# Smaller id loads, sums placed straight into the dots' operand, paired dots in the first tile, and layers one section earlier

**Profile.** How to read it: one execution, slowest core, us unless ns; L and a number is a source line. 1 busy time by engine, 2 the same in 40 slices (tenths; PEclk the granted TensorE clock), 3 DMA queues, 4 the chain that set the end, 5 groups by cost and what they waited for, 6 DMA issues and landing times.

```text
span 153.9 us, 7001 instructions
## 1 busy us (share of the span) xinstructions
PE 137.9 (90%) x3142; PEld 115.6 (75%) x3142; DVE 57.5 (37%) x133; ACT 79.0 (51%) x187; POOL 101.7 (66%) x110
## 2 busy tenths in 40 slices
PE   5878899999999969967799999999997899959984
PEld 5656688888888847756679986789885789947773
DVE  0383998877887420211021221111221022211343
ACT  3627598788878294774241569141579113113200
POOL 4777777777777777777777777777777777710000
DMA  2899999997534997333334333333333333420000
GB/s 92 255 332 380 351 328 307 386 320 237 158 102 121 345 392 242 108 106 105 108 108 113 108 111 112 113 111 109 109 106 105 103 111 102 112 67 4 4 4 7
DMA packets 10496, 24.99 MB, mean 162 GB/s; under 512 B 3041, under 2 KB 3297, under 8 KB 10210
## 3 DMA queue, kind: packets, MB, share of 16 engines
q0 software_dynamic: 4992, 13.64, 28.9%
q1 hardware_dynamic: 5474, 10.90, 20.7%
HBM read 24.53 MB, written 0.00 MB: 159 GB/s over the span
## 4 chain that ended last, share of the span: by engine, by line
PE 75%; DMA 9%; issue 6%; ACT 4%; SPq 3%; DVE 1%; POOL 1%; ACTq 0%; DVEq 0%
PE h_ps L394 15%; PE turned_ps L289 14%; PE dots_ps L339 13%; PE laid_ps L308 13%; PE dots_ps L308 9%; DMA picks_sb<-picks 6%; PE laid_ps L382 5%; DMA x<-tables,rows_sb 3%; ACT xt L593 2%; PE dots_ps L349 2%; SPq L225 2%; ACT xt L549 2%; POOL x L275 1%; PE turned_ps L394 1%; PE dots_ps L394 0%
## 5 line engine op out<-in xcount | busy, mean ns | idle before, releaser
L275 POOL DMA_INDIRECT x<-tables,rows_sb x104 | 101.0, 971 | 32.7 <-issue 27.7
L549 ACT COPY xt<-turned_ps 128x256 f32<-128x256 f32 x90 | 28.3, 382 | 40.1 <-PE turned_ps L289 39.9
L289 PE MATMUL turned_ps<-ident,x 128*128 128x128 f32 x208 | 31.1, 280 | 3.2 <-ACT xt L549 1.6
L339 PE MATMUL dots_ps<-xt 128*32 128x32 f32 x1792 | 25.7, 200 | 4.0 <-issue 3.7
L289 PEld LDWEIGHTS turned_ps<-ident,x 128*128 128x128 f32 x208 | 23.0, 141 | 7.4 <-ACT xt L549 4.3
L339 PEld LDWEIGHTS dots_ps<-xt 128*32 128x32 f32 x1792 | 20.8, 110 | 10.3 <-issue 8.8
L634 DVE TENSOR_SCALAR hot<-picks_sb,row_of_sb 128x512 fp32r<-128x512 int16 x48 | 22.9, 504 | 11.1 <-PE laid_ps L308 3.1
L658 DVE COPY_PREDICATED pairs<-kept_sb,dots_ps 128x256 f32<-128x256 int32 (+2 forms) x17 | 7.4, 436 | 44.3 <-PE dots_ps L339 39.7
L573 ACT CAST high<-loads 128x512 fp32r<-128x512 f32 x24 | 15.0, 626 | 9.4 <-DMA loads<-picked 8.8
L641 DVE TENSOR_TENSOR low<-h_ps,high 128x512 fp32r<-128x512 f32 x24 | 16.3, 679 | 0.4 <-ACT h_ps L577 0.4
L394 PE MATMUL h_ps<-z,loads 128*128 128x128 f32 (+1 forms) x176 | 15.7, 257 | 0.6 <-issue 0.6
(11 more groups left out here) (44 smaller groups left out, 86.5 us busy)
## 6 DMA issues: line engine op xcount, KB each, us to landing
loads<-picked SPq DMA_DIRECT2D x24, 256.0 KB, 7.1
x<-tables,rows_sb POOLq DMA_INDIRECT x104, 3.2
pairs<-zeros SPq DMA_DIRECT2D x2, 512.0 KB, 6.5
dense_sb<-dense SPq DMA_DIRECT2D x1, 1024.0 KB, 5.0
loads<-w SPq DMA_DIRECT2D x1, 1024.0 KB
picks_sb<-picks SPq DMA_DIRECT2D x1, 640.0 KB, 9.8
loads<-w SPq DMA_DIRECT2D x1, 512.0 KB
picks_sb<-picks SPq DMA_DIRECT2D x1, 128.0 KB, 3.7
```

The lines of the kernel that those rows point to most:

```text
L275: nc.gpsimd.indirect_dma_start(x[:, g % X_SLOTS, :], None, tables, bass.IndirectOffsetOnAxis(rows_sb[:, g:g + 1], 0)).then_inc(gathered[g ...
L289: last_one = nc.tensor.transpose(turned_ps[i % 2][:, to:to + P], x[:, g % X_SLOTS, h * P:(h + 1) * P], ident[:, UPPER:])
L339: last_one = nc.tensor.matmul(dots_ps[b % 2][u * wide:(u + 1) * wide, g * wide:(g + 1) * wide], ins, ins, start=(h == 0), stop=(h == HALVE ...
L549: return nc.scalar.copy(xt[:, :, begin:begin + BLOCK, o * QUAD:(o + 1) * QUAD], source.rearrange("p (h s f) -> p h s f", h=HALVES, f=QUAD))
```

**Old kernel.**

| | before |
|---|---|
| time, median of 3 (lowest to highest) | 156.29 us (155.57 to 159.15) |
| profiled execution: time, span | 155.75 us, 153.9 us |
| PE busy | 137.9 us (90%), 3142 matmuls |
| POOL (GpSimd) busy | 101.7 us (66%), 104 gathers |
| ACT (ScalarE) busy, DVE (VectorE) busy | 79.0 us (51%), 57.5 us (37%) |
| granted TensorE clock | 1.00 in every stretch |
| PE busy in 0 to 20, 20 to 55, 55 to 60 us | 15.92, 35.00, 3.30 us |
| PE busy in 60 to 80, 80 to 120, 120 to 154 us | 16.26, 38.10, 29.31 us |

**Computes.**

```python
e = jnp.stack([tbl_0[ids[:, 0]], ..., tbl_31[ids[:, 31]]], axis=1)   # 512 x 32 x 256
dots = jnp.einsum('bnd,bmd->bnm', x, x)
z = dots[:, iu, ju]                                                  # 512 x 496, pairs i < j
h = jnp.concatenate([z, dense_ctx], axis=1)                          # 512 x 512
h = jnp.maximum(h @ W_top1 + b_top1, 0.0)                            # 512 wide
h = jnp.maximum(h @ W_top2 + b_top2, 0.0)                            # 256 wide
y = h @ W_top3
```

**Patch.** The ids of the picked tables are loaded one field at a time, each after the parts of the field before. The second load of row numbers goes out behind the fourth part instead of the third, and VectorE adds the bases after the fourth part instead of the first. The dense input and the zeros of `pairs` go out during the parts, and the zeros are twice as many. For the first quarter of the samples ScalarE copies the sums straight from PSUM into `xt`, per picked table, so that the two copies of five tables after the parts are gone. The dots of the first tile (blocks 0 to 3) take two samples in one matmul of 64 columns, and the mask keeps the two diagonal squares. The layout of tile t now stands at the end of the block after it, layer 1 in the next block, in pieces, layer 2 in the one behind, and so for the third tile too; in blocks whose number leaves 1 or 2 by 4 (beyond block 4), one turn instead of two stands ahead of the first half of the dots.

```diff
 BLOCK_GROUPS = BLOCK // GROUP
-DUO = 1
...
 FIRST_BLOCK = tuple(sum(TILE_BLOCKS[:t]) for t in range(TILES + 1))
...
 LATER_PIECES = 4
...
+                sp.dma_start(picks_sb[:, t, :], picks[:, t * SAMPLES:(t + 1) * SAMPLES].to_broadcast([P, SAMPLES])
+                             ).then_inc(picks_loaded[t], 16)
 
             first = 2 * FIRST_GATHERS
             sp.dma_start(rows_in[:, 0:first], rows[:, 0:first]).then_inc(rows_loaded[0], 16)
             load_part(0)
-            load_picks(0, 1)
+            load_picks(0)
             sp.dma_start(row_of_sb[:, :], row_of).then_inc(row_of_loaded, 16)
-            load_part(1)
-            load_part(2)
-            sp.dma_start(rows_in[:, first:], rows[:, first:]).then_inc(rows_loaded[1], 16)
-            for i in range(3, n_parts):
+            for i in range(1, n_parts):
                 load_part(i)
-                if i == PART_SLOTS - 1:
-                    load_picks(1, N_PICKED)
+                if i == PARTS - 1:
+                    sp.dma_start(rows_in[:, first:], rows[:, first:]).then_inc(rows_loaded[1], 16)
+                if i % PARTS == PARTS - 1 and i < n_parts - 1:
+                    load_picks(i // PARTS + 1)
+                if i == n_parts // 2:
                     sp.dma_start(kept_sb[:, :], kept).then_inc(kept_loaded, 16)
-                if i == n_parts // 2:
                     for to in range(2):
                         sp.dma_start(pairs[to][:, :, :].rearrange("p f g -> p (f g)"),
                                      zeros.to_broadcast([P, DUO * FIELDS * TILE_GROUPS])).then_inc(pairs_zeroed[to], 16)
+                if i == n_parts * 3 // 4:
+                    sp.dma_start(dense_sb[:, :], dense).then_inc(dense_loaded, 16)
 
             sp.wait_ge(staged, n_parts)
...
 
-                    pe.wait_ge(picked_ready, HALVES * (t - 1))
+                    pe.wait_ge(picked_ready, PICK_COPIES * (t - 1))
...
+                        if N_PICKED % 2:
+
+                            pe.wait_ge(picked_ready, PICK_COPIES * (N_PICKED - 1) + 1)
                     if b >= 2:
 
                         pe.wait_ge(pairs_ready, b - 1)
                 groups = range(half * BLOCK_GROUPS // 2, (half + 1) * BLOCK_GROUPS // 2)
-                if TILE_OF[b] == last:
+                if TILE_OF[b] not in PAIRED:
                     for g in groups:
                         last_one = group_dots(b, g, dots_ps[b % 2])
...
-            def layers_piece(b, half):
-
-                for t in range(last - 2):
+            def layers_piece(b, place):
+
+                for t in range(last - 1):
                     behind = b - FIRST_BLOCK[t + 1]
-                    if behind == 1 and half == 0:
+                    if behind == 0 and place == 2:
                         lay_out(t)
-                    if behind == 2:
-                        for n in range(half * n1 // 2, (half + 1) * n1 // 2):
-                            layer1(t, n)
-                    if behind == 3:
-                        layer2(t, half, all_chunks)
-                    if behind == 4 and half == 0:
+                    if behind == 1:
+                        layer1(t, place)
+                        if place == 2:
+                            layer1(t, n1 - 1)
+                    if behind == 2 and place < n2:
+                        layer2(t, place, all_chunks)
+                    if behind == 3 and place == 0:
                         layer3(t)
-                if b == BLOCKS - 3:
-                    if half == 0:
-                        lay_out(last - 2)
-                    else:
-                        for n in range(n1):
-                            layer1(last - 2, n)
-                if b == BLOCKS - 2:
-                    layer2(last - 2, half, all_chunks)
-                    if half == 1:
-                        lay_out(last - 1)
-                        layer3(last - 2)
+                if b == BLOCKS - 2 and place == 2:
+                    lay_out(last - 1)
+                    layer3(last - 2)
 
 
             for b in range(BLOCKS - 1):
-                turn_next(b)
                 more = turn_next(b)
+                if b <= TILE_BLOCKS[0] or b % TILE_BLOCKS[0] in (0, 3):
+
+                    more = more and turn_next(b)
                 for half in range(2):
                     if b > 0:
                         dots(b - 1, half)
-                        layers_piece(b, half)
+                    layers_piece(b, half)
                     more = more and turn_next(b)
                 while more:
                     more = turn_next(b)
+                layers_piece(b, 2)
 
...
-                nc.scalar.copy(later[:, h, t, :], picked_ps[t % 2][h][:, :]).then_inc(picked_ready, 1)
-
-            def copy_later(quarter, h, first, end, begin, samples):
-
-                act.wait_ge(picked_ready, HALVES * end if end < N_PICKED else HALVES * N_PICKED - 1)
-                if end == N_PICKED:
-                    act.wait_ge(last_picked_ready, 1)
+                nc.scalar.copy(later[:, h, t, P:], picked_ps[t % 2][h][:, P:]).then_inc(picked_ready, 1)
+
+            def copy_later(quarter, h, begin, samples):
+
+                act.wait_ge(picked_ready, PICK_COPIES * (N_PICKED - 1) + 1)
+                act.wait_ge(last_picked_ready, 1)
                 if quarter * QUARTER_BLOCKS >= RING:
 
                     act.wait_ge(dots_done, (quarter + 1) * QUARTER_BLOCKS - RING)
                 begin += quarter * P
                 to = begin % RING_SAMPLES
-                return nc.scalar.copy(xt[:, h, to:to + samples, len(FETCHED) + first:len(FETCHED) + end],
-                                      later[:, h, first:end, begin:begin + samples].rearrange("p t s -> p s t"))
+                return nc.scalar.copy(xt[:, h, to:to + samples, len(FETCHED):],
+                                      later[:, h, :, begin:begin + samples].rearrange("p t s -> p s t"))
 
             for part in range(SPLIT_SLOTS):
...
                     split_high(part + SPLIT_SLOTS)
                 if part % PARTS == PARTS - 1:
                     if part < n_parts - 1:
+                        t = part // PARTS
                         for h in range(HALVES):
-                            copy_picked(part // PARTS, h)
+                            copy_picked(t, h)
+
+                        for h in range(HALVES):
+                            nc.scalar.copy(xt[:, h, 0:P, len(FETCHED) + t], picked_ps[t % 2][h][:, 0:P]
+                                           ).then_inc(picked_ready, 1)
                 if part in EARLY_PARTS:
                     copy_turned(copied)
                     copied += 1
 
-            for h in range(HALVES):
-                copy_later(0, h, 0, N_PICKED - 1, 0, P)
             act.wait_ge(hot_used, N_PICKED * CHUNKS)
             sums = picked_ps[(N_PICKED - 1) % 2][0]
...
+                        copy_later(quarter, h, half * P // 2, P // 2).then_inc(later_ready, 1)
 
         @block.vector
...
             for part in range(n_parts):
                 for at in range(PART_CHUNKS):
                     one_hot(part * PART_CHUNKS + at)
                 split_low(part)
-                if part == 0:
+                if part == PARTS - 1:
                     add_base(1, FIRST_GATHERS, GATHERS)
 
...
             dve.wait_ge(weights_loaded, 16 * weight_dmas)
-            for b in range(1, BLOCKS - 2):
-                for t in range(last - 1):
-                    if b == FIRST_BLOCK[t + 1] + 1:
-                        add_dense(t)
-                    if b == FIRST_BLOCK[t + 1] + 4:
+            for b in range(1, BLOCKS - 1):
+                for t in range(last - 2):
+                    if b == FIRST_BLOCK[t + 1] + 3:
                         store_y(t)
                 keep_pairs(b - 1)
-                for t in range(last - 2):
+                for t in range(last - 1):
+                    if b == FIRST_BLOCK[t + 1]:
+                        add_dense(t)
+                    if b == FIRST_BLOCK[t + 1] + 1:
+                        relu1(t)
                     if b == FIRST_BLOCK[t + 1] + 2:
-                        relu1(t)
-                    if b == FIRST_BLOCK[t + 1] + 3:
                         relu2(t)
-            relu1(last - 2)
-            keep_pairs(BLOCKS - 3)
-            relu2(last - 2)
             add_dense(last - 1)
             store_y(last - 2)
             keep_pairs(BLOCKS - 2)
```

More of the change, by code:

```diff
@@ L64 @@
 BLOCK_GROUPS = BLOCK // GROUP
-DUO = 1
+DUO = 2
 UPPER = FIELDS // 2
@@ L72 @@
 TILES = len(TILE_BLOCKS)
+PAIRED = (0,)
 FIRST_BLOCK = tuple(sum(TILE_BLOCKS[:t]) for t in range(TILES + 1))
@@ L81 @@
 RING_SAMPLES = RING * BLOCK
+PICK_COPIES = 2 * HALVES
 LATER_PIECES = 4
@@ L146, in build @@
         rows_loaded = [sem(f"rows_loaded{i}") for i in range(2)]
-        picks_loaded = [sem(f"picks_loaded{i}") for i in range(2)]
+        picks_loaded = [sem(f"picks_loaded{i}") for i in range(N_PICKED)]
```

(19 more changed lines are left out.)

**Estimate beforehand.** The prediction took TensorE's work behind its last gather wait, until 119.86 us, to bound the end. Moved layout and earlier block 13 made 4.1 us; with returning waits and uncertain idle, it took 4.2: 156.3 to 152.1 us, range 150.0 to 154.2.

**Outcome.** Faster: a run takes 1.4% less time than it did.

Over 20 executions each, the changed kernel takes 155.56 us (153.67 to 158.29) and the kernel before 157.92 us (155.57 to 159.15): a ratio of 0.986 with an interval of 0.981 to 0.991. That is 1.4% faster where 2.7% was forecast. The median of three for the kernel before, 156.29 us, lay low in its spread. The traces don't show the whole gain: the page before is of an execution of 155.75 us, close to the shortest of its kernel, so the spans to compare are 153.9 us before and 155.0 and 153.4 us after. What counts for the gain is the ratio; the traces show where time goes.

What follows compares the result with a forecast made beforehand.

Steps and rivals of the forecast that it cites:

- whatever is won before that point only makes TensorE wait longer there: At TensorE's gather wait until 119.86 us: early savings, perhaps 5 to 8 us, pay little by themselves.
- the two readings: Old order put back: either gives back about 4.1 of 4.2 us, or stays within 1 us of the changed kernel.
- 2.7 us sooner: Block 13's work starts when gather 87 is there instead of gather 89, less 0.4 us for a turn falling behind.
- the sum: Behind the last gather wait: 4.1 us from layout and block 13, less 0.5 for gather waits; 3.6 to 5.1, taken 4.2.
- 1.54 us of it: TensorE's idle issue at 136.84 us, which may go or stay.
- the late terms of the sum: Behind the gather wait: layout of 1.81 us moved ahead, block 13 started 2.7 us sooner, less 0.4 and 0.5 us.
- The way to slower that the prediction named: Second row-number load 10 us late for the gather at 18.81 us: end at about 158 us; slower had chance 0.05.

**Why the prediction was wrong, and where it was right.**

**The main cause of the gain.** TensorE is early by the time it gets out of the first tile, and the new order of the layers lets that reach the end. Its first dots start at 55.85 us for 58.97, and paired they no longer starve: its idle time between 56 and 80 us falls from 5.44 to 0.25 us. With the pairs taken out of the changed kernel that idle time was 4.07 us and the ratio to the kernel before 0.999 (0.992 to 1.005), for 0.986 with them: the gain hangs on the early part. The pairs need the rest as well: the kernel before with the pairs alone was at 1.004 (0.998 to 1.010), with a new wait of 1.98 us for a gather until 118.27 us.

**The step that failed first: "whatever is won before that point only makes TensorE wait longer there".** The prediction took the wait for a gather at 119.86 us as fixed, so that only what moved behind it counted. In the old order that holds in the main. With the pairs alone the wait grew from 1.40 to 1.98 us and the time stayed level; 0.8 us of the early time did get past the wait (dots at 119.63 us for 120.47) and went again in a layout of 3.30 us for 1.96 at a granted clock of 0.50. In the new order TensorE turns gathers 86 and 87 at 119.66 us, 2.5 us after they landed, and waits for no gather behind the picked tables. The start of its late work is then set by TensorE itself, and time won early counts. The ratio with the old order put back alone, 0.990 (0.980 to 1.000), doesn't part the two readings; what speaks for this one is that run's trace, with 2.7 us of waits for gathers, and the run with the pairs alone. This error by itself makes a forecast too small. The forecast was too large, and that comes from the next two steps.

**The step that made the gain too large: "2.7 us sooner", for the start of block 13 (the fourteenth block of 32 samples) when gather 87 is there.** 117.2 us was forecast; 119.66 us came, and 120.46 us in the second trace. The start wasn't free. In the kernel before TensorE was through with the work ahead of its wait at 118.46 us (119.86 less 1.40), the turn of gathers 86 and 87 (0.6 us) in it. With the layout of 1.81 us added ahead of that turn, it needed about 2.5 us of early time to start it at 117.2 us; this is an estimate from these rows. So the sum used the very time that the step above had put at nothing. The early time was there, 3.1 us at the first dots, but 2.11 us went in two stops ahead of the turn, until 112.78 and until 116.64 us (2.69 us in the second trace).

**The idle issue was mis-sized.** The prediction let 1.54 us of it go or stay. From 110 us on to the end of block 14's dots it was 5.65 us in the first trace of the changed kernel and 3.89 us in the second. It comes in the middle of runs of equal matmuls, 126 or 127 matmuls after the one before (28+8+64+4+22, 42+4+64+4+12 and 52+8+4+63). The instruction queue moves packets of 16 KB (23 packets, 0.38 MB), and these follow the same beat: they started at 110.0 to 110.5, 114.0 to 114.5, 118.0 to 118.5 and 122.5 to 123.0 us, and the stops ended 2.0 to 2.8 us later each, at 112.78, 116.64, 120.83 and 125.04 us. The new order leaves blocks 11 and 12 with turns, dots, four short matmuls of the last layer and a layout, and no long matmuls of layers 1 and 2 between them, so TensorE is through with what it has before the 3.9 to 4.2 us are over that lie between the ends of such stops. With 640 matmuls fewer (the dots of four tiles paired), the idle issue behind the parts was 1.7 us, for 5.7 in the shorter trace of the changed kernel; TensorE was busy 4.4 us longer, and the time was level at 155.69 us. That the stops are waits for the next block of instructions is inferred from this pattern; the profile names no releaser for them. The Trainium skill, "Runtime: NRT & Kernel Launch", section "Instruction fetch mechanics", has blocks of 16 KiB, 256 instructions each, fetched by the sequencer's own queue, and calls the cost of crossing one "mostly hidden". The trace agrees on the size (16 KB to a packet), and differs on the cost if the stops are such crossings: in matmuls of 32 columns up to 1.92 us of it shows.

**The loads that the prediction didn't price.** The six small tables are loaded in 24 parts, and the change puts 2 MB more among these loads: the zeros are 2 MB for 1 MB, and the dense input (1 MB) is new there. ScalarE then waits 5.90 us for a part until 30.82 us, TensorE idles 1.65 us between 30 and 34 us, and of the 2.7 us by which the second picked table starts sooner (13.30 for 15.99 us) the end of the parts keeps 0.5 us. With the dense input behind the parts, and mask and zeros ahead of the last part, the kernel took 153.39 us, a ratio of 0.974 (0.964 to 0.983), for 0.986 (0.981 to 0.991) of the changed kernel. Where these loads stand is therefore the main cause of the missing gain: about 1.9 us, where 2.1 us lie between the measured ratio of 0.986 and the forecast 0.973 (0.013 of 157.92 us). The intervals just touch, so the size is loose. In that run the turn of gathers 86 and 87 came at 117.47 us, behind a gather wait of 0.26 us, with the layout ahead of it at 115.26 us, and the first layer matmul behind block 14's dots started at 135.44 us, for 138.56 in the kernel before: 3.1 us sooner, where the sum said 3.6 to 5.1. So the late terms of the sum are mostly there once TensorE is early enough. By which way the loads act isn't parted: the first dots started 2.2 us sooner than in the second trace of the changed kernel, and the idle issue behind the parts was 2.0 us shorter as well (3.7 for 5.7 us). Mask, zeros and dense input were moved together, and 1 MB of the zeros and the mask had stood among the parts before the change too; which of them crowds the parts most stays open.

**The time before.** The forecast of 152.1 us stood on 156.29 us, the median of three. Twenty executions gave 157.92 us. The forecast ratio of 0.973 against 0.986 is the fairer measure of the miss, and it is a miss as well: half of the forecast gain came.

**What held.** The gathers weren't delayed by the later load of row numbers: the thirteenth starts at 19.00 us for 18.81, and the bases were added at 10.87 us. The way to slower that the prediction named, row numbers that come too late, had 8 us to spare. GpSimd's pace of 1.25 us stayed, and the last gather left the end free. The tail behind the last turn, forecast as unchanged, is a little longer: 10.2 and 9.9 us in the two traces, for 9.5 before, with a wait for VectorE ahead of the last matmuls of 0.59 and 0.58 us for 0.23.

**What to carry to other kernels.**

When a wait for a supplier shows up near the end, first ask whether the changed order still has that wait: if not, time won at the start can reach the end. Price every load that a diff moves into a busy stretch, even when it is a side effect: here 3 MB in the middle of the parts, 2 MB of them new, cost about 1.9 us at the end, and most of the head start that the smaller id loads gave was gone by the end of the parts. And with long rows of very short matmuls count instructions besides columns; fewer, wider matmuls paid in the first tile, where TensorE idled on issue for 3.4 us, and in the other tiles they cost as much as they brought.

**What the hardware showed that was not expected.**

TensorE stops for 0.2 to 1.9 us inside uniform rows of 128x32 matmuls, about every 127 matmuls, and how long differs between executions of one program: 7.8 and 5.7 us of idle issue in two traces, with spans of 155.0 and 153.4 us. An idle stretch can also cost twice. In the kernel before with the pairs alone, TensorE waited 1.98 us for a gather, had a granted clock of 0.50 from 120 to 122 us (1.2 GHz of 2.4), and a layout took 3.30 us for 1.96. With the old order put back into the changed kernel, three waits of 2.7 us in all were followed by 0.50 from 118 to 124 us. It doesn't always happen: a stop of 1.92 us in the changed kernel, until 138.82 us, and a wait of 1.40 us in the kernel before left the granted clock at 1.00.
